# A three-layer feature-crossing tower on one core: embedding transposes and their row stores one round earlier, a new layout of the rows in DRAM

## The chip, the cores and the metric

The kernel runs on one core of a Trainium2 chip. The metric is the device time of one execution in microseconds (us). The kernel before took 1367.56 us in the median of three runs (1362.07 to 1367.63). The profile is one execution of its own, which took 1365.3 us; the span from its first to its last instruction is 1363.5 us, so 1.8 us lie around it.

Engines have these short names in the rows: PE is TensorE (matrix products and transposes), PEld its weight loads, DVE is VectorE, ACT is ScalarE, POOL is GpSimd, SP is SyncE, which here does nothing but issue DMA transfers; SPq and ACTq are the issue of transfers by SP and ACT.

## The reference, cut to what matters

```python
# B, M, D = 2048, 32, 16 ; three layers of 64
e = stack([tbl_m[ids[:, m]] for m in range(32)], axis=1)     # 2048 x 32 x 16
xk, outs = e, []
for W in (W0, W1, W2):                                       # M x H_prev x 64
    xk = relu(einsum('bmd,bhd,mhk->bkd', e, xk, W))
    outs.append(sum(xk, axis=2))
h = concat([concat(outs, 1), dense_ctx], 1)                  # 2048 x 208
h = relu(h @ W_top1 + b_top1); h = relu(h @ W_top2 + b_top2); y = h @ W_top3
```

Each row looks up 32 embeddings of 16 numbers. Each layer multiplies every embedding with every channel of the layer before, for each d by itself, and contracts the products with a weight.

## The kernel before, in words

**Tiles and steps.** 2048 rows are 16 tiles of 128. A tile is two steps, one for each half of the 16 values of d, so there are 32 steps. A step works on 8 x 128 = 1024 columns (COLS). A step's way through the kernel:

- GpSimd gathers the tile's embeddings (`gather`, L313): 32 indirect transfers per tile, called in halves of 16 (`gather_half`). There are two buffers, `emb0` and `emb1`.
- TensorE transposes the gathered tile (`transpose`, L425) into the PSUM tile `tr`, and ScalarE copies that into `x0t` (`take_x0t`, L528).
- SP stores `x0t` as rows into a DRAM buffer `rows_dram` (`store_rows`, L196 and L199), 5 transfers per tile, 512 bytes in a run. The DRAM buffer holds two tiles.
- From there SP loads, for each step, the patterns of repeated rows that the products need: `rep_a` (`load_a`, 2 transfers of 1 MB, three buffers), `rep_b` (`load_b`, 2 of 1 MB, two buffers) and `partner` (`load_partner`, 7 small ones, one buffer).
- ScalarE copies `partner` into `tr` (`show_partner`, L538) and squares a part of it (`square`, L545).
- VectorE multiplies (`product`, L373): 2 products for layer 0, 7 for layer 1, 6 for layer 2, each into one of 4 `slot` buffers. GpSimd makes one product of layer 1 and one of layer 2 itself (`products`, L334, into `pool_prod`).
- TensorE contracts each slot with weights (L431): 16 matmul rows of the trace for the two slots of layer 0 and 4 rows for the squares; 7 slots at 8 rows and 8 rows for `pool_prod` in layer 1; 16 rows for `pool_prod` and 6 slots in layer 2.
- ScalarE takes a layer's result out of PSUM (`keep_x`, L559), makes a copy with swapped quarters (`keep_s`, L571) and puts both in PSUM for VectorE (`show_x`, L580, and `show_s`, L587).

**Rounds.** The engines go through rounds s = 0, 1, 2, ... written out by hand, each in its own order, and meet in semaphores only. In round s VectorE and TensorE do layer 1 of step s, then layer 0 of step s+1, then layer 2 of step s-1. GpSimd does its product of layer 1 for step s+1, its product of layer 2 for step s, and then `gather_half(s + 5)`:

```python
for s in range(STEPS):
    if s + 1 < STEPS:
        products(1, s + 1)
    products(2, s)
    gather_half(s + 5)
```

Half n belongs to tile n // 2; so the second half of tile i is gathered in round 2i - 4, after GpSimd's product of layer 2 of step 2i - 4. The change leaves these lines as they are.

In even rounds TensorE transposes tile s/2 + 1 inside layer 2 of step s-1, after its first two slots, and ScalarE's `take_x0t` stands after `keep_s(1, s + 1)` and ahead of `show_x(1, s + 1)`. SP's round is: the stores of sums, `load_b(s + 1)` once layer 2 of step s-1 has used its x slots, then in even rounds `store_rows` and a wait until the rows have landed, then `load_partner(s + 2)` and `load_a(s + 2)`.

In the text, step 9 stands for the layer-0 products that begin at 391.68 us, and a pair is an even and an odd round.

Of the kernel before, what the change touches and what calls it, by code (L numbers as in the profile page):

```python
# [73 lines left out]
def cin(nc, dense_t, ids, tables, w_top1, b_top1, w_top2, b_top2, w_top3, w0_pair, w0_swap,  # L74
        w0_own, w1, w2, rows_dram, z_dram, out):
    ctx = ExitStack()
    with ctx:
# [12 lines left out]
        x0t = sb("x0t", [P, M // FB, P])  # L90
# [46 lines left out]
        rows_stored = sem("rows_stored")  # L137
# [39 lines left out]

        @block.sync
        def _(sp):
# [6 lines left out]
            def store_rows(i):  # L186

                if i >= 2:
                    for s in (2 * i - 4, 2 * i - 3):
                        sp.wait_ge(partner_in, 16 * len(PARTNER_BLOCKS) * (s + 1))  # L190
                        for g in range(len(GROUPS)):
                            sp.wait_ge(rep_a_in[s % NA][g], 16 * (s // NA + 1))
                            sp.wait_ge(rep_b_in[s % NB_][g], 16 * (s // NB_ + 1))
                sp.wait_ge(x0t_ready, i + 1)
                for n in range(QUAD // FB):
                    sp.dma_start(bass.AP(tensor=rows_dram.tensor, offset=(ROWS * (i % 2) + FB * n) * TCOLS,  # L196
                                         ap=[[P, P], [QUAD * TCOLS, M // FB], [1, P]]),
                                 x0t[:, :, :]).then_inc(rows_stored, 16)
                sp.dma_start(bass.AP(tensor=rows_dram.tensor, offset=(ROWS * (i % 2) + P) * TCOLS,  # L199
                                     ap=[[P, P], [1, P]]), x0t[:, 0, :]).then_inc(rows_stored, 16)  # L200
# [216 lines left out]
        def _(pe):  # L417
            def transpose(i):

                pe.wait_ge(gathered[i % 2], 16 * M * (i // 2 + 1))  # L420
# [301 lines left out]
```

## Time and profile before

| What | us |
|---|---|
| Median of three runs | 1367.56 |
| The profiled execution | 1365.3 |
| Its span, first to last instruction | 1363.5 |
| TensorE busy in the span | 1168.0 (86%) |
| VectorE | 1113.7 (82%) |
| GpSimd | 918.7 (67%) |
| ScalarE | 829.8 (61%) |
| VectorE waiting for `rep_a` to land | 106.2 |

Busy time is a share of the whole span. The first product of VectorE begins at 69.16 us, and the last 60 us or so are the dense layers at the end, which VectorE has no part in. A line of a timeline gives start, duration, engine, source line, operation, output and input, how many instructions are merged in it, and in brackets how long the engine sat idle before and what ended that.

### The profile page before, as it was taken

Reading aid. Unit: us, or ns where it says so; the run is one execution under the profiler, and the core shown is the slowest. Engines: PE = TensorE matmul, PEld = TensorE weight load, DVE = VectorE, ACT = ScalarE, POOL = GpSimd, SP = SyncE. Lnnn points to the kernel's source line nnn. Section 1 sums busy time; section 2 is a strip of 40 time slices with the busy share of each in tenths; the row PEclk is TensorE's granted clock in tenths of the full one; section 3 lists DMA queues with packets and bytes.
Section 4 is the critical chain, followed back from the end, with each engine's and each line's share of the span. In section 5 each row is a group of like instructions: output and inputs, shape, how many; then the busy total and the mean of one; then the engine's idle time right before and its main releaser. Section 6 shows DMA issues by size and latency. Waiting matters only on the chain.

```text
span 1363.5 us, 13664 instructions
## 1 busy us (share of the span) xinstructions
PE 1168.0 (86%) x4944; PEld 360.2 (26%) x4944; DVE 1113.7 (82%) x505; ACT 829.8 (61%) x877; POOL 918.7 (67%) x582
## 2 busy tenths in 40 slices
PE   0068989989898989989898989989898979999998
PEld 0012322222222222222222222222222222222243
DVE  0068989989798979989798989989798979999810
ACT  0065766677565766577565766677575757677432
POOL 7758888877687776867687787877687784333200
PEclk9989999999899999989898999999898999999999
DMA  2464555454445565454445555454444564454100
GB/s 47 116 204 115 145 176 144 127 169 125 132 121 152 144 176 143 131 166 123 119 129 158 144 176 142 133 163 127 133 128 143 144 175 142 133 164 116 40 6 1
DMA packets 101260, 179.77 MB, mean 132 GB/s; under 512 B 16612, under 2 KB 63460, under 8 KB 101176
## 3 DMA queue, kind: packets, MB, share of 16 engines
q1 hardware_dynamic: 84650, 174.14, 42.5%
q0 software_dynamic: 16384, 4.23, 3.5%
q8 instruction: 39, 0.64, 0.2%
q10 hardware_dynamic: 158, 0.52, 0.1%
q14 instruction: 29, 0.24, 0.1%
HBM read 159.43 MB, written 19.41 MB: 131 GB/s over the span
## 4 chain that ended last, share of the span: by engine, by line
DMA 33%; DVE 21%; PE 17%; issue 11%; SPq 9%; ACT 5%; POOL 2%; ACTq 0%; DVEq 0%
DMA rep_a<-rows_dram 20%; DVE slot L373 19%; PE acc L431 13%; DMA rep_b<-rows_dram 8%; SPq L224 5%; DMA rows_dram<-x0t 4%; SPq L196 3%; ACT s_sb L571 2%; POOL emb L313 2%; DVE z L383 1%; PE s_ps L510 1%; DMA partner<-rows_dram 1%; SPq L215 1%; ACT x_sb L559 1%; ACT relu L595 1%
## 5 line engine op out<-in xcount | busy, mean ns | idle before, releaser
L431 PE MATMUL acc<-slot,w_sb 128*64 128x512 f32 x3840 | 902.7, 617 | 59.1 <-DVE slot L373 58.7
L313 POOL DMA_INDIRECT emb<-in_tbl,ids_sb x512 | 485.2, 948 | 152.5 <-issue 148.7
L431 PEld LDWEIGHTS acc<-slot,w_sb 128*64 128x64 f32 x3840 | 266.6, 141 | 684.0 <-issue 442.9
L334 POOL TENSOR_TENSOR pool_prod<-s_sb,rep_b 128x4096 f32<-128x4096 f32 x32 | 286.6, 8957 | 53.6 <-ACT s_sb L571 53.6
L373 DVE TENSOR_TENSOR slot<-x_ps,rep_a 128x2048 f32<-128x2048 f32 x128 | 286.5, 2279 | 5.0 <-ACT x_ps L580 5.0
L373 DVE TENSOR_TENSOR slot<-x_ps,rep_b 128x2048 f32<-128x2048 f32 x128 | 286.6, 2278 | 1.5 <-PE acc L431 1.5
L571 ACT ACTIVATE s_sb<-x_sb 32x1024 f32<-32x1024 f32 x256 | 270.2, 1055 | 4.1
L373 DVE TENSOR_TENSOR slot<-tr,rep_a 128x2048 f32<-128x2048 f32 x62 | 141.3, 2288 | 157.4 <-DMA rep_a<-rows_dram 93.8
L334 POOL TENSOR_TENSOR pool_prod<-s_sb,rep_a 128x2048 f32<-128x2048 f32 x32 | 146.3, 4572 | 159.2 <-issue 83.8
L373 DVE TENSOR_TENSOR slot<-s_ps,rep_a 128x2048 f32<-128x2048 f32 x98 | 220.8, 2279 | 17.9 <-DMA rep_a<-rows_dram 12.4
L538 ACT ACTIVATE tr<-partner 128x1024 f32<-128x1024 f32 x31 | 31.9, 1028 | 314.9 <-DMA partner<-rows_dram 314.9
L559 ACT ACTIVATE x_sb<-acc 64x512 f32<-64x512 f32 x256 | 151.6, 592 | 73.8 <-PE acc L431 70.7
L431 PE MATMUL acc<-pool_prod,w_sb 128*64 128x512 f32 x768 | 176.5, 595 | 6.3 <-POOL pool_prod L334 6.3
L373 DVE TENSOR_TENSOR slot<-s_ps,rep_b 128x2048 f32<-128x2048 f32 x64 | 143.2, 2277 | 0.0
L595 ACT ACTIVATE relu<-x_sb 64x1024 f32<-64x1024 f32 x64 | 126.9, 1983 | 0.8
L431 PE MATMUL acc<-squares,w_own_sb 32*64 32x512 f32 x128 | 42.7, 746 | 80.7 <-ACT squares L545 80.7
L431 PEld LDWEIGHTS acc<-pool_prod,w_sb 128*64 128x64 f32 x768 | 54.8, 137 | 117.4 <-issue 112.2
L611 ACT ACTIVATE relu<-acc 64x512 f32<-64x512 f32 x64 | 68.1, 1064 | 20.4 <-PE acc L431 19.5
L587 ACT ACTIVATE s_ps<-s_sb 128x1024 f32<-128x1024 f32 x64 | 70.2, 1098 | 3.7 <-DVE slot L373 3.7
L580 ACT ACTIVATE x_ps<-x_sb 128x1024 f32<-128x1024 f32 x64 | 65.1, 1016 | 3.7 <-DVE slot L373 2.9
L425 PE MATMUL tr<-ident,emb 128*128 128x128 f32 x64 | 10.9, 295 | 44.0 <-DMA emb<-in_tbl,ids_sb 44.0
L528 ACT ACTIVATE x0t<-tr 128x512 f32<-128x512 f32 x16 | 9.6, 600 | 56.5 <-PE tr L425 56.5
(41 smaller groups left out, 212.2 us busy)
## 6 DMA issues: line engine op xcount, KB each, us to landing
rep_a<-rows_dram SPq DMA_DIRECT2D x64, 1024.0 KB, 11.5
rep_b<-rows_dram SPq DMA_DIRECT2D x64, 1024.0 KB, 8.6
rows_dram<-x0t SPq DMA_DIRECT2D x64, 256.0 KB
emb<-in_tbl,ids_sb POOLq DMA_INDIRECT x512, 3.2
partner<-rows_dram SPq DMA_DIRECT2D x62, 96.0 KB
partner<-rows_dram SPq DMA_DIRECT2D x31, 128.0 KB
partner<-rows_dram SPq DMA_DIRECT2D x62, 64.0 KB
partner<-rows_dram SPq DMA_DIRECT2D x62, 32.0 KB
```

Source lines behind the costliest of these rows:

```text
L196: sp.dma_start(bass.AP(tensor=rows_dram.tensor, offset=(ROWS * (i % 2) + FB * n) * TCOLS, ap=[[P, P], [QUAD * TCOLS, M // FB], [1, P]]), x ...
L224: sp.dma_start(partner[QUAD * g + FB * lo:QUAD * g + FB * hi, :, :] .rearrange("p c n -> p (c n)"), partner_rows(s, lo, hi, shift))\
L313: nc.gpsimd.indirect_dma_start(emb[i % 2][:, m, :], None, tables[m][:, :], bass.IndirectOffsetOnAxis(ap=ids_sb[:, i % IDS, m:m + 1], axis= ...
L334: nc.gpsimd.tensor_tensor(pool_prod[layer][:, :, :, :], s_sb[layer][:, :, :].unsqueeze(2).broadcast_to([P, 2, n, CH]), rep_tiles(s, t, n), ...
L373: nc.vector.tensor_tensor(slots[n % NSLOT][:, :, 0:width, :], x[:, :, :].unsqueeze(2).broadcast_to([P, 2, width, CH]), rep_tiles(s, t, wid ...
L431: last = nc.tensor.matmul(bank[H * c:H * c + H, :], weight, moving[:, c, :], start=start, stop=stop)
L559: last = nc.scalar.activation(x_sb[layer][H * half:H * half + H, c, :], bank[H * c:H * c + H, :], ACT.Relu)
L571: last = nc.scalar.activation(s_sb[layer][QUAD * quad:QUAD * (quad + 1), :, :], x_sb[layer][of:of + QUAD, :, :], ACT.Copy)
L580: nc.scalar.activation(x_ps[:, :, :], x_sb[layer][:, :, :], ACT.Copy).then_inc(x_ready[layer], 1)
L587: nc.scalar.activation(s_ps[:, :, :], s_sb[layer][:, :, :], ACT.Copy).then_inc(s_ready[layer], 1)
L595: nc.scalar.activation(relu01[H * layer:H * layer + H, :, d:d + 2 * DC].rearrange("k b d -> k d b"), x_sb[layer + 1][0:H, :, :].rearrange( ...
L611: last = nc.scalar.activation(relu2[H * half:H * half + H, :, d:d + DC].rearrange("k b d -> k d b"), bank[H * c:H * c + H, :].rearrange("k ...
```

## The change

The transposes of a tile move one round ahead, from even rounds to odd ones, and inside a round from behind the first two slots of layer 2 to its very beginning; a table `TURN` says which tile is transposed in which round. Each transpose of 128 columns becomes two of 64 (the even and the odd values of d), `x0t` is 64 partitions x 2 halves, and a step's 136 rows lie next to each other in DRAM, in a buffer of four steps (before: two tiles, a row of both steps' columns). So a tile's rows are stored by ten transfers of half the size. SP stores the rows ahead of `load_b(s + 1)`, no longer waits there until they have landed, and issues `load_partner(s + 2)` as the first thing of a round; `load_partner` itself waits for the rows. At the start `partner` of step 0 is loaded ahead of `rep_a`, by ACT and SP together, and `partner` of step 1 by ACT.

```diff
-TR_SLOT = {1: 5, 2: 2}
+TR_SLOT = {1: 5, 2: 0}
+TURN = {0: 1, 2: 2, **{s: (s + 3) // 2 for s in range(3, STEPS - 4, 2)}}
...
-        x0t = sb("x0t", [P, M // FB, P])
+        x0t = sb("x0t", [H, 2, M // FB, P])
...
-            def store_rows(i):
+            def store_rows(s):
...
-                sp.wait_ge(x0t_ready, i + 1)
+                sp.wait_ge(x0t_ready, s // 2 + 1)
+                of = x0t[:, s % 2, :, :]
                 for n in range(QUAD // FB):
...
             def load_partner(s):
 
+                sp.wait_ge(rows_stored[s % 2], 16 * ROWS_DMAS * (s // 2 + 1))
...
             store_rows(0)
-            sp.wait_ge(rows_stored, 16 * ROWS_DMAS)
+            load_partner(0)
             for g in range(len(GROUPS)):
                 load_a(0, g)
-            load_partner(1)
+            store_rows(1)
+            sp.wait_ge(rows_stored[1], 16 * ROWS_DMAS)
...
             for s in range(STEPS - 1):
+                if s >= 3 and s + 2 < STEPS:
+                    load_partner(s + 2)
                 if s % 2 == 0 and s >= 2:
                     store_z01(s // 2 - 1)
                 if s % 4 == 1 and s >= 5:
                     store_z2((s - 5) // 4)
+                if s in TURN:
+                    store_rows(2 * TURN[s])
+                    store_rows(2 * TURN[s] + 1)
+                if s < 3:
+                    load_partner(s + 2)
                 if s >= 1:
                     sp.wait_ge(slot_full, x_slots_end(2, s - 1))
                     sp.wait_ge(pool_full[2], s)
                     load_b(s + 1)
-                if s % 2 == 0 and s + 2 < STEPS:
-                    store_rows(s // 2 + 1)
-                    sp.wait_ge(rows_stored, 16 * ROWS_DMAS * (s // 2 + 2))
                 if s + 2 < STEPS:
-                    load_partner(s + 2)
                     for g in range(len(GROUPS)):
...
-                for j in range(M // FB):
-                    of = emb[i % 2][:, FB * j:FB * (j + 1), :].rearrange("p m d -> p (m d)")
-                    last = nc.tensor.transpose(tr[:, 0, P * j:P * (j + 1)], of, ident[:, :])
+                of = emb[i % 2][:, :, :].rearrange("p m d -> p (m d)")
+                for j in range(M // FB):
+                    for half in range(2):
+                        last = nc.tensor.transpose(tr[0:H, half, P * j:P * (j + 1)],
+                                                   of[:, P * j + half:P * (j + 1):2], ident[:, :])
                 last.then_inc(transposed, 1)
...
-                    layer_of(2, s - 1, s // 2 + 1 if s % 2 == 0 and s + 2 < STEPS else None)
+                    layer_of(2, s - 1, TURN.get(s), s + 1)
...
-                if s % 2 == 0 and s + 2 < STEPS:
-                    take_x0t(s // 2 + 1)
+                if s in TURN:
+                    take_x0t(TURN[s])
```

TensorE, before, in an even round: the second slot of layer 0, then layer 2 (`pool_prod2` first), and the transposes behind its second slot, with what each waits for. `acc` are the two PSUM banks, `w2_sb` the weights of layer 2.

```order
L431 MATMUL acc1<-slot0,w0_sb 64x512 [waits slot_full]
L431 MATMUL acc1<-slot0,w0_sb 64x512 x3
L431 MATMUL acc0<-pool_prod2,w2_sb 64x512 [waits pool_full2,x_kept2]
L431 MATMUL acc0<-pool_prod2,w2_sb 64x512 x7
L431 MATMUL acc0<-slot1,w2_sb 64x512 [waits slot_full]
L431 MATMUL acc0<-slot1,w2_sb 64x512 x3
L431 MATMUL acc0<-slot2,w2_sb 64x512 [waits slot_full]
L431 MATMUL acc0<-slot2,w2_sb 64x512 x3
L425 MATMUL tr<-ident,emb1 128x128 [waits slot_full,gathered1]
L425 MATMUL tr<-ident,emb1 128x128 x3
```

TensorE with the change, the same place of an odd round:

```order
L444 MATMUL acc0<-slot3,w0_sb 64x512 [waits slot_full]
L444 MATMUL acc0<-slot3,w0_sb 64x512 x3
L437 MATMUL tr<-ident,emb0 64x128 [waits slot_full,gathered0,x_kept2]
L437 MATMUL tr<-ident,emb0 64x128 x7
L444 MATMUL acc1<-pool_prod2,w2_sb 64x512 [waits pool_full2]
L444 MATMUL acc1<-pool_prod2,w2_sb 64x512 x7
L444 MATMUL acc1<-slot0,w2_sb 64x512 [waits slot_full]
L444 MATMUL acc1<-slot0,w2_sb 64x512 x3
```

The transposes, now eight, and their wait for the gathers (`gathered0`) stand ahead of all of layer 2.

SP, before, in an even round from `load_b` to the first of `partner`:

```order
L215 DMA rep_b1<-rows_dram 128x2x1024 [waits pool_full2,slot_full]
L215 DMA rep_b1<-rows_dram 128x2x1024
L196 DMA rows_dram<-x0t 128x4x128 [waits rep_a0_in0,partner_in,rep_b1_in0,rep_b0_in1,rep_a0_in1,rep_a2_in1,rep_b1_in1,rep_b0_in0,x0t_ready,rep_a2_in0]
L196 DMA rows_dram<-x0t 128x4x128 x3
L199 DMA rows_dram<-x0t 128x128
L224 DMA partner<-rows_dram 32x1x1024 [waits squared,partner_shown,rows_stored]
```

SP with the change, in an odd round, from the last of `partner` to `load_a`:

```order
L231 DMA partner<-rows_dram 8x1024
L203 DMA rows_dram<-x0t 64x4x128 [waits rep_a2_in1,rep_b0_in1,rep_b0_in0,x0t_ready,rep_a2_in0,partner_in]
L203 DMA rows_dram<-x0t 64x4x128 x3
L206 DMA rows_dram<-x0t 64x128
L203 DMA rows_dram<-x0t 64x4x128 [waits rep_a0_in1,rep_b1_in1,rep_b1_in0,x0t_ready,rep_a0_in0,partner_in]
L203 DMA rows_dram<-x0t 64x4x128 x3
L206 DMA rows_dram<-x0t 64x128
L221 DMA rep_b0<-rows_dram 128x2048 [waits pool_full2,slot_full]
L221 DMA rep_b0<-rows_dram 128x2048
L216 DMA rep_a2<-rows_dram 128x2048 [waits slot_full] x2
```

The stores now wait for `x0t` (`x0t_ready`) ahead of `rep_b`, `partner` goes first, and no wait for the stored rows stands between them and `rep_a`.

## Rows read from the trace of the kernel before

**Rows 1.** The page: busy time and share of each engine over the span.
```profile
PE 1168.0 (86%) x4944; PEld 360.2 (26%) x4944; DVE 1113.7 (82%) x505; ACT 829.8 (61%) x877; POOL 918.7 (67%) x582
```

**Rows 2.** Waits view: engine, output, line, what it waited for: us, times, longest.
```profile
DVE slot L373 <- DMA rep_a<-rows_dram: 106.2, 42, 11.9
```

**Rows 3.** Timeline of VectorE: layer-0 products of steps 4, 9, 28, 29, 30, and what follows step 9's.
```profile
201.97 2.29 DVE L373 TENSOR_TENSOR slot<-tr,rep_a 128x2048 f32<-128x2048 f32 x1 [6.37 <-DMA rep_a<-rows_dram]
...
393.88 2.28 DVE L373 TENSOR_TENSOR slot<-tr,rep_a 128x2048 f32<-128x2048 f32 x1
396.08 4.47 DVE L373 TENSOR_TENSOR slot<-x_ps,rep_a 128x2048 f32<-128x2048 f32 x2
...
1121.88 2.29 DVE L373 TENSOR_TENSOR slot<-tr,rep_a 128x2048 f32<-128x2048 f32 x1 [8.92 <-DMA rep_a<-rows_dram]
...
1157.87 4.47 DVE L373 TENSOR_TENSOR slot<-tr,rep_a 128x2048 f32<-128x2048 f32 x2
...
1196.16 2.29 DVE L373 TENSOR_TENSOR slot<-tr,rep_a 128x2048 f32<-128x2048 f32 x1 [3.05 <-DMA rep_a<-rows_dram]
```

**Rows 4.** Timeline of GpSimd: last gather of tile 0, first product, round 2, round 8.
```profile
41.59 0.95 POOL L313 DMA_INDIRECT emb<-in_tbl,ids_sb  x1 [0.30 <-issue]
...
92.95 4.56 POOL L334 TENSOR_TENSOR pool_prod<-s_sb,rep_a 128x2048 f32<-128x2048 f32 x1 [10.41 <-ACT s_sb L571]
...
216.64 0.95 POOL L313 DMA_INDIRECT emb<-in_tbl,ids_sb  x1 [0.31 <-issue]
...
411.99 8.98 POOL L334 TENSOR_TENSOR pool_prod<-s_sb,rep_b 128x4096 f32<-128x4096 f32 x1 [2.20 <-ACT s_sb L571]
421.11 0.98 POOL L313 DMA_INDIRECT emb<-in_tbl,ids_sb  x1
...
439.92 0.95 POOL L313 DMA_INDIRECT emb<-in_tbl,ids_sb  x1 [0.30 <-issue]
```

**Rows 5.** Timeline of ScalarE in round 8: keep_x, take_x0t and the second keep_s.
```profile
398.39 2.40 ACT L559 ACTIVATE x_sb<-acc 64x512 f32<-64x512 f32 x4 [2.18 <-PE acc L431]
...
405.83 0.60 ACT L528 ACTIVATE x0t<-tr 128x512 f32<-128x512 f32 x1 [0.75 <-PE tr L425]
...
407.51 4.25 ACT L571 ACTIVATE s_sb<-x_sb 32x1024 f32<-32x1024 f32 x4
```

**Rows 6.** Timeline of TensorE: first transposes, layer 2 of steps 2, 7, 8 and 26.
```profile
44.01 1.09 PE L425 MATMUL tr<-ident,emb 128*128 128x128 f32 x4 [44.01 <-DMA emb<-in_tbl,ids_sb]
...
209.77 3.60 PE L431 MATMUL acc<-pool_prod,w_sb 128*64 128x512 f32 x16
...
398.17 3.60 PE L431 MATMUL acc<-pool_prod,w_sb 128*64 128x512 f32 x16
401.61 3.60 PE L431 MATMUL acc<-slot,w_sb 128*64 128x512 f32 x16
405.14 0.66 PE L425 MATMUL tr<-ident,emb 128*128 128x128 f32 x4
...
438.47 3.60 PE L431 MATMUL acc<-pool_prod,w_sb 128*64 128x512 f32 x16
...
1130.52 3.60 PE L431 MATMUL acc<-pool_prod,w_sb 128*64 128x512 f32 x16
```

**Rows 7.** Timeline of TensorE after an idle stretch in round 11.
```profile
506.93 1.97 PE L431 MATMUL acc<-squares,w_own_sb 32*64 32x512 f32 x4 [4.40 <-ACT squares L545]
509.90 6.42 PE L431 MATMUL acc<-slot,w_sb 128*64 128x512 f32 x16 [1.01 <-DVE slot L373]
```

**Rows 8.** Windows there: us, busy PE PEld DVE ACT POOL, granted clock, DMA share, GB/s.
```profile
507.00:508.00 1.00, 1.00 (x4) 0.22 (x4) 0.44 (x1) 1.00 (x2) 0.69 (x2) 0.50 0.56 188
...
515.00:516.00 1.00, 1.00 (x6) 0.37 (x4) 1.00 (x1) 0.00 (x0) 0.73 (x1) 0.74 0.07 8
```

**Rows 9.** Timeline of SP: the first row stores; transfers into rep_b, 395 to 480 us.
```profile
45.75 2.30 SPq L196 DMA_DIRECT2D rows_dram<-x0t  x4
...
DMA to landing us min/median/max: 5.7/7.9/9.6
```

More of the change, by code:

```diff
@@ L56, in slots_end, with turned @@
     return FIRST_SLOT[layer, s] + len(SLOTS[layer])
+def turned(s):
+    return 1 + sum(at < s for at in TURN)
 def row_field(r):
@@ L136, in cin @@
         x0t_ready = sem("x0t_ready")
-        rows_stored = sem("rows_stored")
+        rows_stored = [sem(f"rows_stored{n}") for n in range(2)]
         partner_in = sem("partner_in")
@@ L184, in load_ids @@
                 sp.dma_start(ids_sb[:, i % IDS, :], ids[bass.ts(i, P), :]).then_inc(ids_in[i % IDS], 16)
-            def store_rows(i):
[L188 to L193, printed above, removed]
-                sp.wait_ge(x0t_ready, i + 1)
-                for n in range(QUAD // FB):
[L196 to L200, printed above, removed]
+            def store_rows(s):
+                if s >= DRAM_STEPS:
+                    at = s - DRAM_STEPS
+                    sp.wait_ge(partner_in, 16 * len(PARTNER_BLOCKS) * (at + 1))
+                    for g in range(len(GROUPS)):
+                        sp.wait_ge(rep_a_in[at % NA][g], 16 * (at // NA + 1))
+                        sp.wait_ge(rep_b_in[at % NB_][g], 16 * (at // NB_ + 1))
+                sp.wait_ge(x0t_ready, s // 2 + 1)
+                of = x0t[:, s % 2, :, :]
+                for n in range(QUAD // FB):
+                    sp.dma_start(bass.AP(tensor=rows_dram.tensor,
+                                         offset=(ROWS * (s % DRAM_STEPS) + FB * n) * COLS,
+                                         ap=[[P, H], [QUAD * COLS, M // FB], [1, P]]), of).then_inc(rows_stored[s % 2], 16)
+                sp.dma_start(bass.AP(tensor=rows_dram.tensor, offset=(ROWS * (s % DRAM_STEPS) + P) * COLS,
+                                     ap=[[P, H], [1, P]]), of[:, 0, :]).then_inc(rows_stored[s % 2], 16)
@@ L222, in load_partner @@
                     sp.wait_ge(squared, s)
-                for g, lo, hi, shift in PARTNER_BLOCKS:
+                for g, lo, hi, shift in PARTNER_BLOCKS if s > 0 else PARTNER_BLOCKS[FIRST_ON_ACT:]:
                     sp.dma_start(partner[QUAD * g + FB * lo:QUAD * g + FB * hi, :, :]
@@ L444, in take_bank, with layer_of @@
                 return acc[n % 2]
-            def layer_of(layer, s, turn=None):
+            def layer_of(layer, s, turn=None, after=None):
                 bank = take_bank(layer, s)
@@ L456, in layer_of @@
                     if turn is not None and k == TR_SLOT[layer]:
-                        transpose(turn)
+                        transpose(turn, after)
                     if layer and k == POOL_SLOT[layer]:
@@ L482, in _ @@
                 if s < STEPS:
-                    layer_of(1, s, 1 if s == 0 else None)
+                    layer_of(1, s, TURN[0] if s == 0 else None, 0)
                 if 1 <= s < STEPS - 1:
@@ L526, in take_x0t @@
                 if i > 0:
-                    act.wait_ge(rows_stored, 16 * ROWS_DMAS * i)
-                nc.scalar.activation(x0t[:, :, :].rearrange("p j b -> p (j b)"), tr[:, 0, :], ACT.Copy)\
+                    for half in range(2):
+                        act.wait_ge(rows_stored[half], 16 * ROWS_DMAS * i)
+                nc.scalar.activation(x0t[:, :, :, :].rearrange("p h j b -> p h (j b)"), tr[0:H, :, :], ACT.Copy)\
                     .then_inc(x0t_ready, 1)
@@ L616, in _ @@
             take_x0t(0)
[L617 to L618 removed]
+            act.wait_ge(rows_stored[0], 16 * ROWS_DMAS)
+            for g, lo, hi, shift in PARTNER_BLOCKS[0:FIRST_ON_ACT]:
                 act.dma_start(partner[QUAD * g + FB * lo:QUAD * g + FB * hi, :, :].rearrange("p c n -> p (c n)"),
@@ L622, in _ @@
             square(0)
+            act.wait_ge(rows_stored[1], 16 * ROWS_DMAS)
+            act.wait_ge(partner_shown, 1)
+            act.wait_ge(squared, 1)
+            for g, lo, hi, shift in PARTNER_BLOCKS:
+                act.dma_start(partner[QUAD * g + FB * lo:QUAD * g + FB * hi, :, :].rearrange("p c n -> p (c n)"),
+                              partner_rows(1, lo, hi, shift)).then_inc(partner_in, 16)
             show_partner(1)
```

26 lines of the change are left out of this document (12 added, 14 removed).

## The prediction

> **What bounds the kernel now.** I read the page first. VectorE has the most busy time that is real work, 1113.7 us, TensorE shows more but its matmuls overlap, and GpSimd stands at 67% [rows 1]. Then the waits: VectorE lost 106.2 us to `rep_a`, in 42 waits of up to 11.9 us [rows 2]. The timeline of VectorE shows where: at the layer-0 products of even steps, 6.37 us ahead of step 4, 8.92 ahead of step 28, 3.05 ahead of step 30 [rows 3]. Those are the steps whose rows have just been transposed, stored and loaded back. From step 4 to step 28 the kernel needs 1121.88 - 201.97 = 919.9 us, which is 76.66 us for each of 12 pairs of rounds [rows 3]. VectorE's products start 2.2 us apart (393.88 to 396.08) [rows 3]; a pair has 30 of them and one or two sums of about the same length, 31.5 on average, so 31.5 x 2.2 = 69.3 us if nothing makes it wait. The gap of 7.4 us a pair is what the change is after.
>
> The engine to watch is another one. GpSimd's product for layer 2 begins at 411.99, its gathers at 421.11, the sixteenth of them at 439.92 [rows 4]. That is 9.1 + 18.8 us in which it does nothing else, every round. These sixteen are the second half of tile 6, since they come in round 8 = 2 x 6 - 4.
>
> **The change part by part.**
>
> *The transposes.* Before, tile 6 is transposed in round 10, a whole round after its gathers. Now it is transposed in round 9, ahead of all of layer 2 of step 8. TensorE began that layer at 438.47 [rows 6], when the last gather had not even been issued [rows 4]. At the start a last gather issued at 41.59 let TensorE go on at 44.01 [rows 4, 6], so 2.4 us more. The transposes would have had to wait until 439.92 + 2.4 = 442.3, some 4 us, and this with a VectorE that had lost time to `rep_a` just before. Without that loss TensorE comes earlier and waits longer. So the wait that goes is followed by a new one, and the question is the length of the loop it closes.
>
> That loop runs from one set of transposes to the next, two rounds later. I add it up from the moment when the gathers of a tile have landed:
>
> 1. TensorE does eight transposes (four took 0.66 us [rows 6], so about 1.2), then the 16 matmuls of `pool_prod` (398.17 to 401.61, 3.4 us), then the first slot (half of 401.61 to 405.14, 1.8 us) and about 0.4 us until its end is seen: **6.8 us**. VectorE has by then filled its four slots and can't go on before the first of them is used.
> 2. VectorE makes the two last products of layer 2, then 7 products and a sum for layer 1, then 2 products of layer 0: 12 x 2.2 = **26.4 us** [rows 3].
> 3. TensorE uses the last of these slots. VectorE's product ended at 393.88 + 2.28 = 396.16 and ScalarE began its `keep_x` at 398.39 [rows 3, 5]: **2.2 us**.
> 4. ScalarE works from 398.39 to the end of the second `keep_s` at 407.51 + 4.25 = 411.76 [rows 5]. In that are 1.4 us of `take_x0t` (0.75 idle, 0.60 busy), which the change moves to the other round: 13.4 - 1.4 = **12.0 us**.
> 5. GpSimd starts 0.2 us later, makes its product of layer 2 (9.1 us to the first gather), issues up to the sixteenth gather (18.8) and these land (2.4): **30.5 us** [rows 4, 6].
>
> The sum is 77.9 us, against 76.66 now. Nothing in it can be skipped: each step waits for the one ahead, and `gather_half` has not been moved.
>
> *The clock.* In this loop TensorE has layer 0 ready well before the gathers land: VectorE's path gives about 69 us of work in a loop of 78 or more, so TensorE sits idle 7 to 10 us. After an idle stretch of 4.40 us the trace shows 16 matmuls in 6.42 us where 3.60 is usual [rows 6, 7], with a granted clock of 0.50 (1.2 GHz), and a window of mixed clock only around 515 us, 8.6 us after TensorE went on [rows 8]. The loss of these 16 is 2.8 us. In the new loop the slow stretch falls on step 1, which is on the path. I take 3.0 us a pair, a little above the 2.8 of the row because the transposes are slowed too. The lower bound is 0, if the clock stays up; the upper is 4.3, if all 8.6 us are lost at half speed. The Trainium skill (TensorE: Matmul & The Clock Gate, Terms) puts the penalty of a throttled stretch at its length times one minus the clock's share. By that, the 8.6 us would cost 4.3, and the forecast would come out 15.6 us later.
>
> So a pair takes 77.9 + 3.0 = 80.9 us, 4.2 us more than now. Transposes wait in the odd rounds 3 to 27, with 12 pairs between the first and the last: 12 x 4.24 = **+50.9 us**.
>
> *The front.* TensorE began layer 2 of step 2 at 209.77 [rows 6]; with the change the transposes of tile 3 stand there and wait for a gather that was issued at 216.64 [rows 4], so until 219.1. GpSimd runs without a pause from its first product at 92.95, which itself had waited 10.41 us [rows 4]. Loading `partner` ahead of `rep_a` lets the start come sooner, by something between 0 and that 10.4. I take 2.5, near the low end, as ScalarE still has to get through `partner` of step 1 before it takes the first result, and that load is queued with the same 6 MB of patterns as before: 219.1 - 2.5 - 209.77 = **+6.8 us**, between -1.1 and +9.3.
>
> *The tail.* After the last transposes VectorE reaches layer 0 of step 29 in 6.8 + 3.0 + 10 x 2.2 = 31.8 us. Before, it was 1157.87 - 1130.52 = 27.3 us from the same layer of TensorE [rows 3, 6]. Then the wait of 3.05 us at step 30 falls away [rows 3]: 4.5 - 3.1 = **+1.4 us**, and -1.6 with the clock up.
>
> *The stores.* SP now waits for `x0t` ahead of `rep_b`. Ten transfers, at 2.30 / 4 = 0.58 us each [rows 9], are 5.8 us. ScalarE's copy of 1024 columns takes about 1.0 us. So `rep_b` is issued some 9.4 us after the gathers landed and its first half is there 5.7 to 9.6 us after that [rows 9], at 15 to 19. VectorE needs it for its fifth product of item 2, at 6.8 + 3.0 + 4 x 2.2 = 18.6. It costs nothing, but with little to spare; if it comes late, every microsecond is one on the path. `rep_a` and `partner` now have a round to land and hide behind it. The runs of 8 KB in place of 4 KB can only help loads that are already hidden. The bigger copy on ScalarE falls into the wait.
>
> *The sum* against the profiled execution: 1365.3 + 50.9 + 6.8 + 1.4 = **1424 us**. That execution lies 2.3 us under the median of the runs shown, which changes nothing. With the lower bounds it is 1365.3 + 14.9 - 1.1 - 1.6 = 1377, with the upper 1365.3 + 66.5 + 9.3 + 2.7 = 1444.
>
> **The rivals.**
>
> *The gathers are early enough* and only the wait for `rep_a` goes. The Trainium skill (Perfetto Trace Analysis, Identifying the Most-Contended Engine) would have one take the engine with the highest occupancy as the bound and close the gaps in it; by that VectorE counts, and GpSimd has a third of the span to spare. Worked out from rows it gives 12 x (69.3 - 76.66) = -88 us, less 3 at the tail and 2 to 3 at the start: 1271 us. For it speaks that GpSimd's busy share is only 67% [rows 1]. Against it speaks the order: the gathers stand behind a product that can't begin before layer 1 of the same step is done, so a free GpSimd doesn't help. Chance 0.06.
>
> *No change to speak of.* The loop is as I say, but the handovers overlap better and the clock stays up: at 76.7 us a pair the 12 pairs give nothing, and start and end about cancel: 1365 us. Chance 0.05. A measurement of this kernel tells about 0.5% from no change, 7 us.
>
> *`rep_b` comes late as well.* If the ten stores take twice as long, because their rows queue ahead of `rep_b` in the same queue, `rep_b` lands 5 us after the need, and a pair takes 86 us: 1424 + 60 = 1484 us. It decides from a landing later than 18.6 us after the gathers. For it speaks that the margin is 0 to 4 us, against it that nothing else is in the queue then. Chance 0.09.
>
> **How the numbers follow.** The forecast has 0.80, at 1424, with 1377 to 1444 as its own range. The range I give leaves out the two outer ends: 1380 to 1450. Slower by over 0.5% means over 1374 us: the forecast and the late `rep_b`, 0.89. Faster 0.06, the same 0.05.
>
> **What would show it.** In the profile after, TensorE's transposes should wait for the gathers' transfers in every odd round from 3 to 27, 7 to 10 us each, and VectorE's waits for `rep_a` should be nearly gone, with waits for TensorE (a slot's use) in their place, some 11 us a pair. Layer-0 products of steps 4 and 28 should be about 970 us apart. The granted clock should be at half at the beginning of layer 2 in odd rounds. It is wrong if the transposes find their gathers landed, if pairs are under 76 us, or if VectorE waits for `rep_b`.

## The result, and the profile after

The changed kernel takes **1426.4 us** in the median (1424.8 to 1426.8), the kernel before 1367.6: a ratio of 1.0438, 95% interval 1.041 to 1.0465. The forecast was 1424. The profiled execution of the changed kernel spans 1422.8 us, 59.3 more than before.

The page, busy time and share of each engine, to be held against [rows 1]:

```profile
PE 1164.0 (82%) x5008; PEld 368.9 (26%) x5008; DVE 1110.4 (78%) x505; ACT 842.6 (59%) x877; POOL 917.1 (64%) x582
```

ScalarE has 12.8 us more work than before and TensorE's weight loads 8.7; no other engine has more. The shares of the four engines fell all the same, so what came is waiting. The waits view of the changed kernel (engine, output, line, what it waited for: us in all, times, longest):

```profile
POOL pool_prod L345 <- ACT s_sb L585: 180.8, 33, 25.8
...
DVE slot L384 <- PE acc L444: 131.5, 15, 12.3
PE tr L437 <- issue: 100.9, 13, 9.4
```

VectorE's 106 us for `rep_a` [rows 2] are gone; 131.5 us for TensorE stand in their place, in 15 waits, and TensorE waits 13 times at the transposes. GpSimd waits for ScalarE's `s_sb`. These three are one circle. One turn of it follows, TensorE first, with the start of the next turn:

```profile
542.04 3.65 PE L444 MATMUL acc<-slot,w_sb 128*64 128x512 f32 x16
555.02 1.90 PE L437 MATMUL tr<-ident,emb 128*64 128x128 f32 x8 [9.32 <-issue]
556.85 5.63 PE L444 MATMUL acc<-pool_prod,w_sb 128*64 128x512 f32 x16
...
635.45 1.90 PE L437 MATMUL tr<-ident,emb 128*64 128x128 f32 x8 [7.40 <-issue]
```

VectorE in the same turn: its first product of layer 2 that had to wait, the layer-0 products, the next.

```profile
564.24 4.49 DVE L384 TENSOR_TENSOR slot<-s_ps,rep_a 128x2048 f32<-128x2048 f32 x2 [12.21 <-PE acc L444]
...
586.22 4.48 DVE L384 TENSOR_TENSOR slot<-tr,rep_a 128x2048 f32<-128x2048 f32 x2
590.62 4.48 DVE L384 TENSOR_TENSOR slot<-x_ps,rep_a 128x2048 f32<-128x2048 f32 x2
```

ScalarE: `keep_x` and the second `keep_s` of that turn.

```profile
592.93 2.40 ACT L573 ACTIVATE x_sb<-acc 64x512 f32<-64x512 f32 x4 [2.19 <-PE acc L444]
...
600.71 4.26 ACT L585 ACTIVATE s_sb<-x_sb 32x1024 f32<-32x1024 f32 x4
```

GpSimd: its layer-2 product, the first of sixteen gathers and the last.

```profile
605.19 8.97 POOL L345 TENSOR_TENSOR pool_prod<-s_sb,rep_b 128x4096 f32<-128x4096 f32 x1 [0.86 <-ACT s_sb L585]
614.30 0.98 POOL L324 DMA_INDIRECT emb<-in_tbl,ids_sb  x1
...
633.06 0.94 POOL L324 DMA_INDIRECT emb<-in_tbl,ids_sb  x1 [0.30 <-issue]
```

Read in order: transposes at 555.02, VectorE goes on at 564.24 (9.2 us), its twelve products end at 590.7 (26.5), `keep_x` begins at 592.93 (2.2), the second `keep_s` ends at 604.97 (12.0), the next transposes begin at 635.45 (30.5). That is 80.4 us, and every step follows at once on the one ahead. The turn shown is one of the longer ones: pairs go by turns of about 80.4, 79.5 and 79.0.

Where the 59.3 us lie, by the place of TensorE at which the transposes now stand: its first visit in an odd round moved from 209.77 [rows 6] to 233.53, **+23.8**; from there to the last, 12 pairs took 959.3 us (to 1192.80) where they had taken 920.8 [rows 6], **+38.5**; the rest of the span is 230.0 for 233.0, **-3.0**.

### The profile page after: what moved, and what is told of

It is laid out like the page before. It is cut to its first block, busy times and chain, and to the rows that moved or that the text cites. A ratio compares the mean times of both kernels' runs of the same rounds, so it can differ in the third digit from the quotient of the medians.

```text
span 1422.8 us, 13872 instructions
## 1 busy us (share of the span) xinstructions
PE 1164.0 (82%) x5008; PEld 368.9 (26%) x5008; DVE 1110.4 (78%) x505; ACT 842.6 (59%) x877; POOL 917.1 (64%) x582
## 4 chain that ended last, share of the span: by engine, by line
DVE 27%; PE 24%; issue 22%; DMA 16%; SPq 4%; POOL 3%; ACT 3%; ACTq 0%; DVEq 0%; POOLq 0%
DVE slot L384 25%; PE acc L444 18%; DMA rep_b<-rows_dram 13%; POOL emb L324 3%; SPq L203 3%; DMA partner<-rows_dram 3%; PE tr L437 2%; ACT s_sb L585 1%; DVE z L401 1%; PE s_ps L523 1%; DVE z L394 1%; SPq L221 1%; SPq L206 1%; POOL pool_prod L345 1%; ACT x0t L542 1%
## 5 line engine op out<-in xcount | busy, mean ns | idle before, releaser
L444 PE MATMUL acc<-slot,w_sb 128*64 128x512 f32 x3840 | 872.4, 600 | 54.9 <-DVE slot L384 54.6
L444 PEld LDWEIGHTS acc<-slot,w_sb 128*64 128x64 f32 x3840 | 261.9, 137 | 657.7 <-issue 435.1
L384 DVE TENSOR_TENSOR slot<-x_ps,rep_b 128x2048 f32<-128x2048 f32 x128 | 287.0, 2283 | 18.8 <-issue 13.4
L444 PE MATMUL acc<-pool_prod,w_sb 128*64 128x512 f32 x768 | 191.2, 636 | 6.7 <-POOL pool_prod L345 6.7
L601 ACT ACTIVATE s_ps<-s_sb 128x1024 f32<-128x1024 f32 x64 | 67.3, 1052 | 171.7 <-DVE slot L384 171.7
L437 PE MATMUL tr<-ident,emb 128*64 128x128 f32 x128 | 27.9, 391 | 145.2 <-issue 100.9
L609 ACT ACTIVATE relu<-x_sb 64x1024 f32<-64x1024 f32 x64 | 127.3, 1990 | 18.3 <-DVE z L394 16.3
L444 PE MATMUL acc<-squares,w_own_sb 32*64 32x512 f32 x128 | 36.1, 642 | 46.6 <-ACT squares L559 46.6
L542 ACT ACTIVATE x0t<-tr 64x1024 f32<-64x1024 f32 x16 | 16.3, 1017 | 89.1 <-PE tr L437 89.1
L437 PEld LDWEIGHTS tr<-ident,emb 128*64 128x64 f32 x128 | 18.8, 163 | 160.7 <-issue 157.9
```

Of the source, the lines that this page charges most:

```text
L384: nc.vector.tensor_tensor(slots[n % NSLOT][:, :, 0:width, :], x[:, :, :].unsqueeze(2).broadcast_to([P, 2, width, CH]), rep_tiles(s, t, wid ...
L437: last = nc.tensor.transpose(tr[0:H, half, P * j:P * (j + 1)], of[:, P * j + half:P * (j + 1):2], ident[:, :])
L444: last = nc.tensor.matmul(bank[H * c:H * c + H, :], weight, moving[:, c, :], start=start, stop=stop)
L601: nc.scalar.activation(s_ps[:, :, :], s_sb[layer][:, :, :], ACT.Copy).then_inc(s_ready[layer], 1)
L609: nc.scalar.activation(relu01[H * layer:H * layer + H, :, d:d + 2 * DC].rearrange("k b d -> k d b"), x_sb[layer + 1][0:H, :, :].rearrange( ...
```

## The experiments

The theory: the circle through the gathers sets the pair because the transposes stand at the head of layer 2, and the start lost time to something else. Pair means below are differences between transposes, from tile 3's to the last; those of the changed kernel are 79.9 (79.7 without the first pair, which took 83.0).

**The gathers' length** (`x_split`). The 32 gathers are split 24 and 8.

```diff
-  gather(n // 2, range(M // 2 * (n % 2), M // 2 * (n % 2 + 1)))
+  gather(n // 2, range(24 * (n % 2), (24, M)[n % 2]))
```

> The 32 gathers of a tile are split 24 and 8 between GpSimd's two rounds in place of 16 and 16; the same work is done. Theory, the loop from transposes to transposes through GpSimd's second half of the gathers sets the pair of rounds: the step of the loop that took 30.3 us in the trace of the changed kernel (605.19 to 635.45) has half as many gathers left in it, some 10 us fewer of its 30, so a pair falls from 79.9 by 7 to 10 us as far as VectorE's own work of some 70 a pair lets it, and 12 pairs make the kernel 50 to 90 us shorter: 1340 to 1375. Rival, the transposes are late for another reason (SP's stores, the transfers of rep_a, the clock): no change, 1420 to 1432.

Measured: 1377.4 us, ratio to the kernel before 1.0072 (1.0047 to 1.0097), pairs of 74.9. That is 2 us above the interval expected. The same gathers, only eight of them taken out of the circle, are worth 49 us: the circle binds. The pair fell by 5.0 where 7 to 10 were expected; in the trace the 24 gathers of the other round push the eight back. GpSimd behind those 24, in `x_split`:

```profile
522.09 4.59 POOL L345 TENSOR_TENSOR pool_prod<-s_sb,rep_a 128x2048 f32<-128x2048 f32 x1
526.61 8.99 POOL L345 TENSOR_TENSOR pool_prod<-s_sb,rep_b 128x4096 f32<-128x4096 f32 x1
```

Neither product waits: GpSimd works without a pause from 483.25 to the eighth gather at 544.54, and TensorE transposes at 547.02.

**The clock** (`x_warm`, then `x_warm9`). While TensorE waits for the gathers, it runs extra matmuls into `tr`.

```diff
+  if i >= 4:
+      for _ in range(30):      # x_warm9: 9
+          nc.tensor.matmul(tr[0:H, 0, :], w12_sb[1][:, 0, :], ..., start=True, stop=True)
   pe.wait_ge(gathered[i % 2], 16 * M * (i // 2 + 1))
```

> TensorE runs 30 small extra matmuls into the tile of the transposes while it waits for the gathers, in odd rounds from tile 4 on; the transposes overwrite what they leave, so this is work added and none left out. Theory, the clock's fall after the wait is a term of the loop: the stretch from the transposes to VectorE's first slot of layer 2 took 9.2 us where full clock gives 6.8, so a pair falls by 2.4 us and 12 pairs by 29: about 1397 (1392 to 1408). Rival, the clock costs nothing because VectorE or the gathers wait for something else just as long: 1422 to 1430. Second rival, 30 extra matmuls run longer than the wait of some 9 us and push the transposes back: slower than 1430.

Measured: 1611.8 us, 1.1777 (1.1729 to 1.1824), pairs of 95.6. The second rival holds: an extra matmul is two rows of 432 ns, not one of 228, so 30 fill 25.9 us (500.36 to 526.27); the 443 ns and 26.5 us of the next expectation are a little high. It says nothing of the clock.

> As the run with extra matmuls, with 9 in place of 30. In that run 30 of them filled 26.5 us (60 records of 443 ns), so each is 0.89 us, and 9 fill 8.0 us of a wait that had been 9.3. Theory, the clock's fall after the wait is a term of the loop worth up to 2.4 us a pair: nothing is pushed back, the clock stands at its upper level when the transposes begin, a pair falls from 79.9 to some 77.5, and 12 of them give 1395 to 1402. Rival, the clock's loss is absorbed elsewhere: 1422 to 1430.

Measured: 1406.2 us, 1.0253 (1.0236 to 1.027), pairs of 77.9 after the first. With the granted clock at 1.00, transposes at 551.54 let VectorE go on at 557.98, after 6.4 us, as in every pair of this run. The changed kernel took 9.2 in the turn shown and 8.4 on average, so the clock cost 2.0 a pair, and the pair gets 1.7 of them back: in every second odd round the transposes follow the extra matmuls without a wait, 2.6 us after the last gather in place of 2.4, so these had run a little too long. The clock is a real term of the circle. The time is 4 us above the interval expected.

**The start** (`x_front`, `x_front2`). SP loads `partner` of step 1 ahead of its patterns, as before; the second run also puts the stores of rounds 0 and 2, and the loads of `partner` with them, behind `load_b`.

```diff
 store_rows(1)
-sp.wait_ge(rows_stored[1], 16 * ROWS_DMAS)
+load_partner(1)
 ...
-act: seven act.dma_start(partner ..., partner_rows(1, ...))
```

> Only the partner rows of step 1 are loaded by SP ahead of its rep_a and rep_b of step 1, as in the kernel before; all else is the changed kernel. Theory, these rows came 15 us later because ScalarE's queue issued them while 6 MB of SP's were under way: VectorE's start of step 1 falls back to some 85 us from 99, the first pairs shift by 13 to 15 us with it, the loop of 12 pairs stays at 79 to 80: about 1412 (1408 to 1416). Rival, the 24 us lost at the front come from round 2's stores ahead of rep_b and hide the gain: 1420 to 1428.

Measured: 1413.4 us, 1.0329 (1.0288 to 1.0371). The theory holds. In the changed kernel ScalarE issues these seven loads while SP issues 6 MB of patterns. ScalarE there, and VectorE's product behind it:

```profile
70.83 4.46 ACTq L641 DMA_DIRECT2D partner<-rows_dram  x7
98.00 1.03 ACT L552 ACTIVATE s_ps<-partner 128x1024 f32<-128x1024 f32 x1 [27.27 <-DMA partner<-rows_dram]
```

```profile
99.06 4.49 DVE L384 TENSOR_TENSOR slot<-s_ps,rep_a 128x2048 f32<-128x2048 f32 x2 [24.79 <-ACT s_ps L552]
```

In the kernel before the same loads went through SP at 70.19, ahead of the patterns, and ScalarE had them at 83.17. With SP's order back, VectorE's product comes at 85.42.

> The run with the partner rows of step 1 on SP (1413) and a second edit: in rounds 0 and 2 SP issues the stores and the partner rows behind the load of rep_b in place of ahead of it; the odd rounds from 3 stay as the change has them. Theory, what is left of the 24 us that the start lost is round 2, where VectorE waits 14.3 us for a rep_b issued 11 us late behind ten stores and seven partner loads: this wait goes, the next rep_a comes later and gives some 5 of it back (the kernel before waited 6.4 us there), so 8 to 10 us are won and the pairs stay at 79.7: 1402 to 1407. Rival, the round is held by its gathers anyway: 1411 to 1416.

Measured: 1408.9 us, 1.0267 (1.0242 to 1.0291): 4.6 won, half of what was expected. VectorE's wait for `rep_b` went, but some 27 us further on it stood still all the same. VectorE in `x_front`:

```profile
201.31 2.29 DVE L384 TENSOR_TENSOR slot<-x_ps,rep_b 128x2048 f32<-128x2048 f32 x1 [14.25 <-issue]
...
227.96 4.49 DVE L384 TENSOR_TENSOR slot<-s_ps,rep_a 128x2048 f32<-128x2048 f32 x2 [1.94 <-PE acc L444]
```

and in `x_front2`:

```profile
227.95 4.49 DVE L387 TENSOR_TENSOR slot<-s_ps,rep_a 128x2048 f32<-128x2048 f32 x2 [11.45 <-PE acc L447]
```

The same product at the same time, but held by something else. TensorE's transposes of tile 3, in `x_front` and in `x_front2`:

```profile
221.52 1.09 PE L437 MATMUL tr<-ident,emb 128*64 128x128 f32 x8
219.81 1.90 PE L440 MATMUL tr<-ident,emb 128*64 128x128 f32 x8 [8.96 <-issue]
```

In `x_front` they find the gathers landed, and `rep_b` had held the round; in `x_front2` they wait for the gathers. What was won came in the first pair, 79.4 for 83.8: in it `x_front` waits for the `rep_b` of round 3 as well, 4.2 and 1.6 us, and `x_front2` does not.

**The place of the transposes, and the two queues behind it.** Slot 5 of layer 2 in place of slot 0 (`x_slot5`); SP's stores behind its loads (`x_sp`, in rounds 0 and 2 behind `load_b` only); ScalarE's `take_x0t` at the end of its round (`act`); the first two alone, and all of them together. `act` was not run alone.

```diff
# slot5
-  if turn is not None and k == TR_SLOT[layer]:
+  if turn is not None and k == (5 if layer == 2 and s > 1 else TR_SLOT[layer]):
# sp: in odd rounds from 3
-  store_rows x2; load_b(s + 1); load_a(s + 2)
+  load_b(s + 1); load_a(s + 2); store_rows x2
# act: from round 3
-  keep_s(1, s + 1); take_x0t(TURN[s]); show_x(1, s + 1, ...); ...; show_s(1, s + 1, ...)
+  keep_s(1, s + 1); show_x(1, s + 1, ...); ...; show_s(1, s + 1, ...); take_x0t(TURN[s])
```

> One edit to the changed kernel: in odd rounds the transposes stand at slot 5 of layer 2 in place of slot 0; ScalarE's and SP's orders stay. Theory, the place of the transposes at the head of layer 2 alone makes the 79.9 us pairs, so most of the loss goes: the wait of TensorE at the transposes vanishes, and what is left over VectorE's 70 us a pair is ScalarE's early wait for the transposes, ahead of its own work of the round, and rep_b behind the stores. With pairs of 72 to 77: 1330 to 1390. Rival, ScalarE's wait for the transposes, which now come some 15 us later in the round, holds up its next x_ps and s_ps as long as the gathers did before: pairs of 79 or more, 1420 to 1450.

Measured: 1450.7 us, 1.0575 (1.0557 to 1.0592), pairs of 81.3. The rival's time, to within a microsecond, but not quite its reason. TensorE no longer waits at the transposes; the circle is open. Two other waits of VectorE took its place. ScalarE and VectorE in one round of `x_slot5`:

```profile
572.51 1.02 ACT L542 ACTIVATE x0t<-tr 64x1024 f32<-64x1024 f32 x1 [6.33 <-PE tr L437]
573.55 1.03 ACT L594 ACTIVATE x_ps<-x_sb 128x1024 f32<-128x1024 f32 x1
```

```profile
574.68 4.49 DVE L384 TENSOR_TENSOR slot<-x_ps,rep_a 128x2048 f32<-128x2048 f32 x2 [4.52 <-ACT x_ps L594]
585.31 2.29 DVE L384 TENSOR_TENSOR slot<-x_ps,rep_b 128x2048 f32<-128x2048 f32 x1 [6.14 <-issue]
```

4.5 us for `x_ps`, which stands behind `take_x0t`, and 6.1 for `rep_b`, which SP issued only at 580.42, behind the ten stores.

> One edit to the changed kernel: SP issues the row stores behind the load of rep_b in rounds 0 and 2, and behind the load of rep_a in the odd rounds from 3. Theory, the loop through the gathers binds and the stores do not: the pairs stay at 79 to 80, only round 2's wait of 13 us for rep_b can go: 1410 to 1427. Rival, the stores ahead of rep_b, some 7 us in SP's queue in each odd round, are a term of the pair: 12 pairs are 5 to 7 us shorter, 1340 to 1370.

Measured: 1453.9 us, 1.0598 (1.0581 to 1.0616). Both theories miss: pairs are 2.0 us longer, by turns 80.4 and 83.5. The longer ones have a gather that lands late. GpSimd's last gather and TensorE's transposes, in `x_sp`:

```profile
723.84 0.94 POOL L327 DMA_INDIRECT emb<-in_tbl,ids_sb  x1 [0.30 <-issue]
```

```profile
730.30 1.90 PE L440 MATMUL tr<-ident,emb 128*64 128x128 f32 x8 [13.39 <-issue]
```

6.5 us from issue to use, where the changed kernel has 2.4 (633.06 to 635.45) and the next odd round of `x_sp` 2.5 (808.26 to 810.73). The window says what was in the way, in `x_sp` (us, busy of PE PEld DVE ACT POOL, granted clock, DMA share, GB/s):

```profile
725.00:730.00 5.00, 0.00 (x0) 0.00 (x0) 0.00 (x0) 0.00 (x0) 4.30 (x1) 0.50 0.95 389
```

SP had issued `rep_b` at 723.27, ahead of that gather, and 2 MB filled the DMA engines. With the stores in front, as the change has them, `rep_b` left after the gathers had landed. In the next odd round it was issued at 809.85, behind the last gather, and cost nothing. So it goes in all 13 odd rounds: in seven, `rep_b` is issued 0.6 to 0.9 us ahead of the last gather, which is used 6.0 to 6.6 us after its issue; in the six between it is 2.3 to 2.5.

> Slot 5 and SP's order together, ScalarE's order as in the change. The run with slot 5 alone had pairs of 81.4: VectorE's own 70.3, 4.5 of waiting for x_ps behind ScalarE's wait for the transposes, 6.3 for rep_b behind the stores. Theory, these add up: SP's order takes the 6.3 away and leaves 4.5, pairs of 74.8, 12 of them 79 less than 1451: 1365 to 1385. Rival, the transposes late plus the stores later make rep_a of the next step late: 1400 or more.

Measured: 1361.6 us, 0.9928 (0.9904 to 0.9952), pairs of 75.0. The pair is as the theory has it (74.8 expected), but VectorE's waits for `x_ps` are not all of 4.5 us. By turns they are 4.3 to 4.7 and 5.8 to 7.4, on average 5.6, nearly all that the pair has over VectorE's own 69.3. One of the longer ones:

```profile
541.42 4.49 DVE L387 TENSOR_TENSOR slot<-x_ps,rep_a 128x2048 f32<-128x2048 f32 x2 [7.37 <-ACT x_ps L597]
```

The time is a little lower than expected because start and tail are shorter too.

> Slot 5 and ScalarE's order together, SP's order as in the change. Theory, the wait of 4.5 for x_ps goes, but the eviction x0t comes some 4 us later, the stores with it, and rep_b stands behind the stores: VectorE, which arrives 4.5 earlier, waits 13 to 15 us for rep_b, pairs of 83 to 86, slower than with slot 5 alone: 1465 to 1510. Rival, ScalarE's early wait was the main loss of slot 5 and rep_b's is no more than its 6: pairs of 77, 1390 to 1410.

Measured: 1480.6 us, 1.0786 (1.0761 to 1.0812), pairs of 83.5. The theory holds. VectorE:

```profile
598.20 2.29 DVE L384 TENSOR_TENSOR slot<-x_ps,rep_b 128x2048 f32<-128x2048 f32 x1 [12.78 <-issue]
```

Slot 5 alone, SP's order alone, and the slot with ScalarE's order are each slower than the change.

> The fast combination (1271) with one of its four edits taken back: the transposes stand at slot 0 of layer 2 again, as in the change. Theory, with the transposes at the head of layer 2 the loop through the gathers closes whatever ScalarE and SP do: pairs of 80 to 82 as in the run with SP's order alone, less 13 us for the start: 1425 to 1445. Rival, the order on ScalarE and SP was what mattered and the slot is worth little: under 1330.

This is `act`, `sp` and SP's `partner` of step 1, without the slot. Measured: 1436.7 us, 1.0466 (1.0441 to 1.0491), pairs of 81.9, as the theory has it. They go by turns of 79.2 and 84.6, with the same late gather as in `x_sp`.

> Four edits together: in odd rounds the transposes stand at slot 5 of layer 2 in place of slot 0, ScalarE takes their result at the end of its round, SP's stores stand behind the load of rep_b in place of ahead of it, and the partner rows of step 1 go by SP as before. Theory, the loop binds only because the transposes stand at the head of layer 2: at slot 5 the gathers have some 20 us more, nothing waits for them, and a pair falls to VectorE's own work of some 69 to 71 us: about 1290 (1270 to 1315). Rival, the gathers set the pair by GpSimd's own rate wherever the transposes stand: 1400 to 1415. Second rival, rep_a or rep_b becomes late when the pair shrinks, as in the kernel before with its 76.7 us a pair: 1340 to 1370.

All four. Measured: **1271.2 us, 0.9293 (0.9255 to 0.933)**, pairs of 69.2. It beats both kernels. The page and VectorE's waits of `x_all`:

```profile
PE 1137.7 (90%) x5008; PEld 363.5 (29%) x5008; DVE 1109.1 (87%) x505; ACT 838.9 (66%) x877; POOL 917.9 (72%) x582
```

```profile
DVE slot L387 <- ACT tr L555: 62.2, 1, 62.2
DVE slot L387 <- DMA rep_a<-rows_dram: 20.4, 5, 12.7
```

The 62.2 are the wait for the first product, the 20.4 lie before 204 us, and from there to 1184 VectorE doesn't wait once. The gathers are as long as ever; TensorE gets to the transposes when they have landed or nearly so. In every second odd round it still waits, 1.2 us on average:

```profile
498.94 1.09 PE L440 MATMUL tr<-ident,emb 128*64 128x128 f32 x8 [1.47 <-DMA emb<-in_tbl,ids_sb]
```

**The layout without the move** (`x_layout_front`). The changed kernel with the move undone. Besides the layout it keeps the finer wait for the stored rows and the earlier load of `partner` of step 0.

```diff
-TR_SLOT = {1: 5, 2: 0}
-TURN = {0: 1, 2: 2, **{s: (s + 3) // 2 for s in range(3, STEPS - 4, 2)}}
+TR_SLOT = {1: 5, 2: 2}
+TURN = {s: s // 2 + 1 for s in range(0, STEPS - 2, 2)}
 # SP: load_b, stores, partner, load_a; partner of step 1 by SP
```

> The changed kernel with the move undone: transposes in even rounds at slot 2 of layer 2, SP's order and the partner rows of step 1 as in the kernel before. What stays of the change is the layout (d even and odd, adjacent rows in DRAM, the transposes split in two) and the loads of the pattern rows ahead of the tiles. Theory, the time was set by the order and the layout is worth nothing: within 15 us of the kernel before, 1355 to 1380, VectorE still waits some 100 us for rep_a. Rival, fewer packets (86156 for 101260) shorten rep_a's landing from 11.5 to 8.6 us and with it those waits of VectorE: 1290 to 1345. Second rival, the split transposes and their evictions cost TensorE and ScalarE time in the loop: over 1385.

Measured: 1337.8 us, 0.9743 (0.9726 to 0.9761), pairs of 74.7 for 76.7. The first rival's time, but not its reason: what is left of the change is worth 2.6% where `rep_a` is waited for, and VectorE's wait for it fell from 106.2 us to 86.0, yet `rep_a` itself took longer to land, not less. Its transfers in the kernel before and in `x_layout_front` (KB each, median us from issue to landing):

```profile
rep_a<-rows_dram SPq DMA_DIRECT2D x64, 1024.0 KB, 11.5
rep_a<-rows_dram SPq DMA_DIRECT2D x64, 1024.0 KB, 13.4
```

It is issued sooner. SP in an even round of the kernel before:

```profile
558.35 6.38 SPq L196 DMA_DIRECT2D rows_dram<-x0t  x4
564.77 2.33 SPq L199 DMA_DIRECT2D rows_dram<-x0t  x1
570.01 4.59 SPq L224 DMA_DIRECT2D partner<-rows_dram  x7
574.65 0.90 SPq L210 DMA_DIRECT2D rep_a<-rows_dram  x2
```

and in `x_layout_front`:

```profile
552.36 2.98 SPq L203 DMA_DIRECT2D rows_dram<-x0t  x4
555.38 0.81 SPq L206 DMA_DIRECT2D rows_dram<-x0t  x1
556.42 2.57 SPq L203 DMA_DIRECT2D rows_dram<-x0t  x4
559.03 0.66 SPq L206 DMA_DIRECT2D rows_dram<-x0t  x1
559.80 4.51 SPq L231 DMA_DIRECT2D partner<-rows_dram  x7
564.36 0.82 SPq L216 DMA_DIRECT2D rep_a<-rows_dram  x2
```

From the first store to `rep_a` it is 16.3 us before and 12.0 now: ten half-size stores leave the queue sooner than five, and `partner` follows them without the 2.9 us of waiting. How much of that is the layout in DRAM and how much the finer wait wasn't tried apart.

## Why the prediction was right, point by point

**The circle.** Right in kind and in each step. Forecast and measured, in us: steps 1 with the clock 9.8 and 9.2, step 2 26.4 and 26.5, step 3 2.2 and 2.2, step 4 12.0 and 12.0, step 5 30.5 and 30.5; together 80.9 and 80.4. These are the steps of the turn shown; on average step 1 is shorter, as the next two points say. That GpSimd's gathers close the circle, `x_split` shows; that it is the place of the transposes, `x_all` against `x_all_slot0` shows, 1271 and 1437 by that edit alone.

**The clock.** A term as forecast, but too big: 3.0 were set, from [rows 7], and 2.0 were lost on average. At full clock step 1 takes 6.4 us (`x_warm9`; 6.8 were forecast). The changed kernel has about 9.2, 8.2 and 7.8 by turns. After the turn shown, VectorE went on 8.3 us after the transposes at 635.45, then 7.8 after those at 714.92:

```profile
643.71 4.49 DVE L384 TENSOR_TENSOR slot<-s_ps,rep_a 128x2048 f32<-128x2048 f32 x2 [9.06 <-PE acc L444]
714.92 1.90 PE L437 MATMUL tr<-ident,emb 128*64 128x128 f32 x8 [9.32 <-issue]
722.71 4.49 DVE L384 TENSOR_TENSOR slot<-s_ps,rep_a 128x2048 f32<-128x2048 f32 x2 [10.77 <-PE acc L444]
```

In the turn shown the 16 matmuls of `pool_prod` took 5.63 us for 3.60 [rows 6]. Windows of the changed kernel (columns as above):

```profile
559.00:560.00 1.00, 1.00 (x4) 0.24 (x2) 0.00 (x0) 0.97 (x2) 0.00 (x0) 0.50 0.56 128
560.00:561.00 1.00, 1.00 (x4) 0.24 (x2) 0.00 (x0) 0.99 (x2) 0.00 (x0) 0.57 0.87 198
561.00:562.00 1.00, 1.00 (x8) 0.40 (x6) 0.00 (x0) 0.99 (x2) 0.00 (x0) 1.00 0.88 196
```

The clock was up again before VectorE went on. The Trainium skill (TensorE: Matmul & The Clock Gate, Terms), with the 8.6 us of [rows 8], had given 4.3; its formula fits with the stretch that was really at half, 555.02 to about 560.9: half of it is 2.9, and 9.2 - 6.4 = 2.8 were lost.

**The pairs.** +50.9 forecast, +38.5 measured. The mis-sized term is step 1 with the clock, 9.8 forecast and 8.4 on average; the other steps of the turn shown are 71.2, so a pair comes to 79.6, and 79.7 is the average after the first. The first, 83.0, went at full clock but had the two waits for `rep_b` below. The place of the transposes before moved 76.73 a pair where [rows 3] gave 76.66. The layer-0 products of steps 4 and 28 stand 951.4 us apart (225.16 to 1176.51), where some 970 were forecast.

**The front.** This step failed: +6.8 forecast, between -1.1 and +9.3, and +23.8 measured. The prediction let `partner` ahead of `rep_a` bring 2.5 us and wrote of `partner` of step 1 that it is "queued with the same 6 MB of patterns as before". Before, it went ahead of them in SP's queue; now it went beside them from ScalarE's, and landed 14.8 us later (98.00 for 83.17). GpSimd's first product came as much later (107.78 for 92.95 [rows 4]), and its last gather of tile 3 with it (231.17 for 216.64 [rows 4]). `x_front` gets 13.0 of this back. With that undone 221.52 - 209.77 = 11.8 are left in `x_front`, and 219.81 - 209.77 = 10.0 in `x_front2`, where the gathers alone hold the transposes: near the upper bound. `partner` of step 0 ahead of `rep_a` brought nothing: the first product of VectorE came at 69.79, before at 69.16.

**The tail.** +1.4 forecast, between -1.6 and +2.7 by the clock, and -3.0 measured. Step 1 with the clock took 7.8 us after the last transposes (VectorE went on at 1200.58) in place of 9.8. And the kernel before had waited another 1.9 us for `rep_a` at steps 30 and 31, which the forecast left out. That makes -2.5; the last 0.5 wasn't followed.

So the total came out within 3 us because +17.0 at the front, -12.4 in the pairs and -4.4 at the tail nearly cancel. The direction and the mechanism were shown; the closeness was luck.

**The stores.** Right for the odd rounds from 5 on: VectorE didn't wait for `rep_b` there. It did wait for the `rep_b` issued in round 2, 13.4 us, and for that of round 3, which the prediction had not seen:

```profile
252.37 2.29 DVE L384 TENSOR_TENSOR slot<-x_ps,rep_b 128x2048 f32<-128x2048 f32 x1 [3.54 <-PE acc L444]
256.31 2.29 DVE L384 TENSOR_TENSOR slot<-x_ps,rep_b 128x2048 f32<-128x2048 f32 x1 [1.65 <-DMA rep_b<-rows_dram]
```

The profile puts the first of these down to TensorE, but the first half of `rep_b`, issued at 247.66, landed 4.6 us later, just ahead of it. The prediction had named a wait for `rep_b` as a sign of being wrong; neither of these lies in the eleven pairs after the first, which make up more than half of the loss.

**The rivals.** The first, gathers early enough and 1271 us, is what `x_all` reaches. That it is met to the microsecond is chance, as `x_all` has three more edits, but its pairs are VectorE's own 69.2: the saving was there, at slot 5 with the queues in order and not at slot 0. The Trainium skill's rule of the engine with the highest occupancy (Perfetto Trace Analysis, Identifying the Most-Contended Engine) fits `x_all`, where VectorE has no gap left. For the change it misleads: the circle through GpSimd, which was busy 64%, set the pair. `rep_b` late as well, 1484 us, is in size what `x_slot5_act` became (1481), there because the stores themselves started later.

## What to carry to other kernels

Moving a step ahead by one round can tie the end of a round to its beginning: before doing it, walk from the moved step through every engine's order until it comes back to itself, and compare that circle with the work of the busiest engine. Here a wait at the head of TensorE's layer 2 was one step of such a circle; five slots further back the same wait was nearly free, but only after what stood behind it on the other queues (ScalarE's copies, SP's loads) had been put in front. Edits that were slower one by one were the fastest together, so follow the new wait rather than drop the edit.

## What was not expected of the hardware

- A large transfer delayed small ones of another queue: with 2 MB of `rep_b` under way (389 GB/s, DMA share 0.95) the last gather was usable 6.5 us after its issue, else 2.4, by turns through all odd rounds of `x_sp`. Seven small loads on ScalarE's queue, beside 6 MB on SP's, landed after 27 us; ahead of them on SP's own queue after 13.
- The extra matmuls of `x_warm`, of the same shape as the kernel's own in the trace, took 432 ns a row (60 rows in 25.91 us, granted clock 1.00), the kernel's own 228 (16 in 3.65). Those go to the two halves of a bank by turns, the extra ones all to the same half; whether that is why wasn't tried.
